# An audio tower with mixture of experts: ten expert tiles moved among the last batch's steps, with two tile tables

### What is the reference?

```python
def tower(x):                                   # x (8, 750, 192)
    h = relu(pw(conv7(x)) + b_pw); h = max_pool2(h)          # (8, 375, 192)
    h = layernorm(real(fft2(h))) * gamma + beta
    u = layernorm(h)
    q, k, v = silu(u @ Wq), silu(u @ Wk), silu(u @ Wv)       # 12 heads of 16
    a = (q @ k.T * decay) @ v * sigmoid(u @ Wg1 @ Wg2)
    h = h + layernorm(a @ Wo) * ln_w + ln_b
    u = layernorm(h)
    logits = u @ Wg + bg                        # 8 experts, top 2, softmax of the two
    for e in range(8):                          # W1 (192, 768), W2 (768, 192)
        h = h + gate[:, e:e+1] * (relu(u @ W1[e] + b1[e]) @ W2[e] + b2[e])
    return h
```

### What does the change do?

Ten tiles listed early.

The counts after six batches are summed while the last batch attends, and a first table lists the first ten complete tiles (counts rounded down). These ten run among the steps of the last batch's projection, norms and routing, written out in the order of each engine's queue. A second table lists the other 44, and the loop runs those. For this the first weights are loaded one stage earlier, the last batch's scores go to other buffers (`last_scores`), the last batch's PSUM tiles of the routing step to banks 1 and 7 (`place_of`), transposed rows and outputs of the tiles get one bank each where they had two, and the identity products of that stretch go. The scatter of the last batch is parted in two.

```diff
+EARLY = 10
+        last_scores = [t[0:CH, 0:NH * CH].rearrange("p (h n) -> p h n", h=NH)
+                       for t in (area[0], area[1], wide[:, 4 * S:4 * S + 2 * S_IN])]
...
+        def final(b):
+            return isinstance(b, int) and b == B - 1
+        def place_of(name, k, c):
+            at = {"o": (1, 7), "x2T": (1, 7), "lg": (1,), "rank": (7,)}[name][k]
+            return ps[at] if final(c) else bank("C", name, k)
...
             run(None, None, B - 1, B - 2, 1)
-            run(None, None, None, B - 1, 0)
...
         def tiles(eng, run):
-            for j in range(4):
-                run(j, j % 2, j // 2)
-            with eng.Fori(2, MAXTILES // 2 - 1) as jj:
+            with eng.Fori(EARLY // 2, MAXTILES // 2 - 1) as jj:
... SyncE
+                if final(b):
+                    sp.wait_ge(cosine_ps.sem, cosine_ps.count(B - 1))
+                    sp.wait_ge(av_ps.sem, av_ps.count(B - 2))
+                    load_w1(sp, range(1, E))
...
-                    sp.wait_ge(av_ps.sem, av_ps.count(B - 1))
-                    load_w1(sp, range(1, E))
-                    sp.dma_start(b2_rows, a["b2"].partition_broadcast(128)).then_inc(b2_in.sem, 16)
...
+            sp.wait_ge(table_sb.sem, table_sb.count(0))
+            sp.wait_ge(xT_ps.sem, xT_ps.count(B - 1))
+            sp.wait_ge(x2_sb.sem, x2_sb.count(B - 2))
+            load(0, 0, 0)
+            load(1, 1, 0)
+            sp.wait_ge(av_ps.sem, av_ps.count(B - 1))
+            sp.dma_start(b2_rows, a["b2"].partition_broadcast(128)).then_inc(b2_in.sem, 16)
+            load(2, 0, 1)
+            load(3, 1, 1)
+            sp.wait_ge(resid_sb.sem, resid_sb.count(B - 1))
+            sp.dma_start(total[(B - 1) * S:TOK, :].rearrange("(t p) d -> p t d", p=CH),
+                         resid[:, (B - 1) * NC_:NT, :]).then_inc(resid_late[1].sem, 16)
+            for j in range(4, 8):
+                load(j, j % 2, j // 2)
+            sp.wait_ge(fill_at_sb.sem, fill_at_sb.count(0))
+            fill_regions(sp, range(0, E // 2))
+            load(8, 0, 4)
+            load(9, 1, 4)
+            sp.wait_ge(table_sb.sem, table_sb.count(1))
             sp.wait_ge(scattered.sem, scattered.count(B - 1))
             sp.wait_ge(filled.sem, 16 * E)
             sp.wait_ge(empty_in.sem, empty_in.count(0))
             tiles(sp, load)
... GpSimd
-            pool.wait_ge(resid_out.sem, resid_out.count(B - 1))
+            pool.wait_ge(resid_out.sem, resid_out.count(B - 3))
+            inverse_std(B - 1, 2, cvar_sb, crstd_sb, 0)
+            inverse_std(B - 1, 3, cvar_sb, crstd_sb, 1)
+            for j in range(4):
+                send(j, j % 2, j // 2)
+            scatter(B - 1, (0,))
+            send(4, 0, 2)
+            scatter(B - 1, (1,))
+            for j in range(5, EARLY):
+                send(j, j % 2, j // 2)
+            for landed in resid_late:
+                pool.wait_ge(landed.sem, 16)
             tiles(pool, send)
... ScalarE
                     keep_gate(b, 0)
+                    act.wait_ge(table_sb.sem, table_sb.count(0))
+                    act.wait_ge(w1_in.sem, w1_in.count(0))
+                    act.wait_ge(b1_sb.sem, b1_sb.count(0))
+                    act.wait_ge(av_ps.sem, av_ps.count(B - 1, 0))
+                    weights(0, 0)
                     keep_gate(b, 1)
+                    act.wait_ge(av_ps.sem, av_ps.count(B - 1, 1))
+                    weights(1, 1)
...
+            row_tile(0, 0)
+            row_tile(1, 1)
+            hidden(0, 0)
+            weights(2, 0)
+            row_tile(2, 0)
+            norm_o(B - 1)
+            hidden(1, 1)
+            weights(3, 1)
+            row_tile(3, 1)
+            hidden(2, 0)
+            norm_x2(B - 1)
+            weights(4, 0)
+            row_tile(4, 0)
+            hidden(3, 1)
+            keep_x2T(B - 1, 0)
+            keep_x2T(B - 1, 1)
+            weights(5, 1)
+            row_tile(5, 1)
+            hidden(4, 0)
+            weights(6, 0)
+            row_tile(6, 0)
             act.wait_ge(fill_at_sb.sem, fill_at_sb.count(0))
             fill_regions(act, range(E // 2, E))
+            hidden(5, 1)
+            weights(7, 1)
+            row_tile(7, 1)
... VectorE
                     stats_r(c)
+                    tile_table(0)
                     decay_chunk(b, 0)
...
+            stats_o(B - 1)
+            destination(0, 0, 0)
+            destination(1, 1, 0)
+            hidden_rest(0, 0)
+            destination(2, 0, 1)
+            hidden_rest(1, 1)
+            destination(3, 1, 1)
+            dve.wait_ge(b2_in.sem, b2_in.count(0))
+            weigh(0, 0, 0)
+            scale_o(B - 1)
+            add_resid(B - 1)
+            stats_r(B - 1)
+            weigh(1, 1, 0)
+            hidden_rest(2, 0)
+            destination(4, 0, 2)
+            repeat_x2(B - 1)
+            weigh(2, 0, 1)
+            hidden_rest(3, 1)
+            destination(5, 1, 2)
+            choose(B - 1)
+            weigh(3, 1, 1)
+            hidden_rest(4, 0)
+            destination(6, 0, 3)
+            place(B - 1)
+            weigh(4, 0, 2)
+            hidden_rest(5, 1)
+            destination(7, 1, 3)
+            tile_table(1)
+            weigh(5, 1, 2)
+            for j in range(6, EARLY):
+                dve_tile(j, j % 2, j // 2)
             tiles(dve, dve_tile)
... TensorE
+            def totals(late):
+                if late:
+                    pe.wait_ge(counts_sb.sem, counts_sb.count(B - 1))
+                    pe.wait_ge(lg_sb.sem, lg_sb.count(B - 1))
+                else:
+                    pe.wait_ge(counts_sb.sem, counts_sb.count(B - 3))
+                    pe.wait_ge(y_sb.sem, y_sb.count(B - 1))
+                mm(ps[1][:, 0:E], ones[0:CH, :], counts[:, :], start=True, stop=True).then_inc(n_ps.sem, 1)
...
                     output(c, 1)
+                    bias_columns()
+                    totals(0)
                     queries(b, 0)
...
-                if c is not None and b is None:
-                    keep_clock(46)
...
-                if c is not None and b is None:
-                    keep_clock(5)
...
-            keep_clock(50)
...
+            rows_in(0, 0, 0)
+            output(B - 1, 0)
+            output(B - 1, 1)
+            rows_in(1, 1, 0)
             up(0, 0, 0)
+            tile_step(0, 0, 0)
+            tile_step(1, 1, 0)
+            tile_step(2, 0, 1)
+            transpose_x2(B - 1, 0)
+            transpose_x2(B - 1, 1)
+            up(4, 0, 2)
+            router(B - 1)
+            rows_in(5, 1, 2)
+            down(3, 1)
+            up(5, 1, 2)
+            rank(B - 1)
+            rows_in(6, 0, 3)
+            down(4, 0)
+            totals(1)
+            for j in range(5, EARLY):
+                if j == 8:
+                    pe.wait_ge(table_sb.sem, table_sb.count(1))
+                tile_step(j, j % 2, j // 2)
             tiles(pe, tile_step)
```

More of the change, by code:

```diff
@@ L214, in build @@
         tile_sum = sb("tile_sum", [CH, E])
+        early_past = sb("early_past", [128, EARLY, E])
+        early_step = sb("early_step", [128, EARLY, E])
+        step_of = sb("step_of", [128, E])
+        open_of = sb("open_of", [128, E])
+        taken = sb("taken", [128, E])
+        next_step = sb("next_step", [128, E])
+        late_j = sb("late_j", [128, MAXTILES])
         n_f = sb("n_f", [128, E])
@@ L355, in build @@
         resid_out = event("resid_out", 16)
+        resid_late = [event(f"resid_late{n}", 16) for n in range(2)]
         trash_out = event("trash_out", 16)
@@ L635, in decay_k, with scatter @@
                     .to_broadcast([CH, NC_ - 1, D]), ALU.mult).then_inc(k_dec_sb.sem, 1)
-            def scatter(c):
+            def scatter(c, choices=(0, 1)):
                 pool.wait_ge(slots_sb.sem, slots_sb.count(c))
-                apart(pool)
-                for k in range(2):
+                if final(c) and 0 in choices:
+                    nc.gpsimd.tensor_tensor(idle[0:1, 5:6], idle[0:1, 1:2], idle[0:1, 1:2], ALU.add)
+                elif 0 in choices:
+                    apart(pool)
+                for k in choices:
                     for i in range(NC_):
@@ L864, in norm_x2, with keep_b1, weights, row_tile @@
                 last.then_inc(x2_sb.sem, 1)
+            def keep_b1():
+                act.wait_ge(b1_ps.sem, b1_ps.count(0))
+                nc.scalar.activation(store[:, :, F + F // 2:W1_COLS],
+                                     ps[0][:, 0:E * FC].rearrange("p (e m) -> p e m", e=E),
+                                     ACT.Copy).then_inc(b1_sb.sem, 1)
+            def weights(j, p):
+                e = act.value_load(table[0:1, 0, ds(j, 1)], min_val=0, max_val=E - 1)
+                if begun(j - 2):
+                    act.wait_ge(hid_ps.sem, hid_ps.count(j - 2))
+                if begun(j - 2):
+                    act.wait_ge(hid_a.sem, hid_a.count(j - 2))
+                if begun(j - 2):
```

(121 more changed lines are left out.)

119 lines of the change are left out of this document (46 added, 73 removed).

### Where does the old version spend its time?

One profiled execution on the slowest core, in us unless ns is written; L12 is line 12 of the kernel. 1 busy time (PEld: TensorE's weight loads), 2 busy tenths in 40 slices (PEclk: granted clock), 3 DMA queues, 4 the chain that ended last, 5 costly groups with the idle time before them and its releaser, 6 DMA issues.

```text
span 676.2 us, 15586 instructions
## 1 busy us (share of the span) xinstructions
PE 608.4 (90%) x4649; PEld 502.4 (74%) x4650; DVE 356.3 (53%) x1259; ACT 282.2 (42%) x683; POOL 247.9 (37%) x340
## 2 busy tenths in 40 slices
PE   2888899898998999999989789999999999999981
PEld 1785657575675767757658679999999999999981
DVE  3465577877787777764553333444344443444440
ACT  2247254361634527144250114454454544545440
POOL 2022233626527173342625042334343343433431
PEclk9989899997999979799899699999999999999996
DMA  3411333121011210010104742332332323323224
GB/s 98 140 52 35 117 165 89 48 53 35 21 45 46 51 46 17 11 36 18 48 18 139 219 125 40 55 49 47 55 46 50 49 47 55 46 50 48 48 31 148
DMA packets 44990, 42.86 MB, mean 63 GB/s; under 512 B 15693, under 2 KB 41765, under 8 KB 44780
## 3 DMA queue, kind: packets, MB, share of 16 engines
q1 hardware_dynamic: 29436, 25.29, 13.4%
q0 software_dynamic: 14160, 16.53, 13.0%
q10 hardware_dynamic: 1360, 0.60, 0.4%
HBM read 27.24 MB, written 17.42 MB: 66 GB/s over the span
## 4 chain that ended last, share of the span: by engine, by line
PE 72%; POOL 8%; issue 7%; DVE 4%; ACT 3%; SPq 2%; DMA 2%; POOLq 0%; ACTq 0%; DVEq 0%
PE ps L1721 16%; PE ps L1704 11%; PE ps L1478 7%; PE ps L1709 7%; POOL routed L642 5%; PE ps L1437 5%; PE ps L1405 3%; PE ps L1504 3%; PE ps L1541 2%; PE ps L1420 2%; PE ps L1737 2%; PE ps L1456 2%; PE ps L1409 2%; POOL rstd L616 1%; PE ps L1375 1%
## 5 line engine op out<-in xcount | busy, mean ns | idle before, releaser
L1721 PE MATMUL ps<-w,wide 128*128 x648 | 116.7, 330 | 3.9 <-issue 1.9
L947 ACT ACTIVATE area<-store 128x1158 f32 x54 | 63.2, 1170 | 123.4 <-DVE wide L1338 122.0
L1721 PEld LDWEIGHTS ps<-w,wide 128*128 128x128 f32 x648 | 103.9, 190 | 9.7 <-issue 9.5
L684 POOL DMA_INDIRECT total<-wide,dest x54 | 84.2, 1560 | 25.4 <-issue 13.5
L1704 PE MATMUL ps<-wide,area 128*128 128x128 f32 x648 | 82.4, 278 | 0.0
L1704 PEld LDWEIGHTS ps<-wide,area 128*128 128x128 f32 x648 | 80.5, 194 | 0.1
L1355 DVE SCALAR_TENSOR_TENSOR wide<-ps,gate_of,x_area 128x192 f32<-128x192 f32 x54 | 22.6, 418 | 103.1 <-PE ps L1721 103.1
L613 POOL TENSOR_TENSOR minus<-fill,mv 125x3 f32<-125x3 f32 x32 | 11.9, 373 | 173.5 <-DVE mv L1010 173.4
L368 POOL TENSOR_TENSOR idle<-idle 1x1 f32<-1x1 f32 x62 | 11.3, 183 | 170.4 <-DVE wide L1355 138.3
L1338 DVE TENSOR_SCALAR wide<-ps,area 128x128 f32<-128x128 f32 x162 | 46.9, 345 | 39.4 <-issue 35.4
L642 POOL DMA_INDIRECT routed<-x,slots x48 | 59.2, 1233 | 17.5 <-issue 17.5
(11 more groups left out here) (184 smaller groups left out, 1059.0 us busy)
## 6 DMA issues: line engine op xcount, KB each, us to landing
x_area<-routed SPq DMA_DIRECT2D x54, 129.5 KB, 2.0
w<-in_w POOLq DMA_DIRECT2D x1, 4608.0 KB, 14.4
store<-in_w SPq DMA_DIRECT2D x8, 384.0 KB
x_area<-in_x SPq DMA_DIRECT2D x7, 375.0 KB
total<-resid SPq DMA_DIRECT2D x8, 281.2 KB
out_rows<-total SPq DMA_DIRECT2D x1, 2250.0 KB, 9.1
store<-in_w SPq DMA_DIRECT2D x16, 96.0 KB
x_area<-in_x SPq DMA_DIRECT2D x14, 72.0 KB
```

What stands on the lines that cost most here:

```text
L684: nc.gpsimd.indirect_dma_start(total, bass.IndirectOffsetOnAxis(ap=dest[p][:, 0:1], axis=0), yo[p][:, :], None, compute_op=ALU.add).then_i ...
L947: nc.scalar.activation(w1[p], store[:, ds(e, 1), :].rearrange("p o w -> p (o w)"), ACT.Copy).then_inc(w1_sb.sem, 1)
L1721: last = mm(ps[6 + p][:, 0:D], hid[p][:, m, :], w2[:, ds(e, 1), m, :].rearrange("p o d -> p (o d)"), start=(m == 0), stop=(m == FC - 1))
```

### How long did it take before?

| | |
|---|---|
| time, median of 3 runs | 683.43 us (680.92 to 684.13) |
| profiled execution, its own time | 678.08 us |
| its span | 676.2 us |
| mean granted TensorE clock | 0.954 |
| PE busy | 608.4 us (90%) |
| DVE, ACT, POOL busy | 356.3, 282.2, 247.9 us |
| chain that ended last, by engine | PE 72%, POOL 8%, issue 7%, DVE 4%, ACT 3% |

### Faster or slower?

The kernel now needs 3.9% less time.

| | before | after |
|---|---|---|
| time, median of 4 runs | 682.17 us (679.93 to 684.13) | 655.54 us (653.19 to 658.41) |
| profiled execution, its own time | 678.08 us | 655.58 us |
| its span | 676.2 us | 653.8 us |
| mean granted TensorE clock | 0.954 | 0.941 |

The ratio is 0.9612 with an interval of 0.9561 to 0.9664: faster by 26.6 us in the medians. The profiled execution of before lies some 4 us under its median and is the shortest on record of that kernel (its other executions took 678.46 to 686.33 us), so the two spans differ by 22.4 us only.

A forecast was written before the change was run, and what follows sets the result against it. The prediction took the last batch's chain as the bound where the change acts, TensorE afterwards. The eleventh tile's start gains 451.7 - 423 = 29 us, less 2 for unseen waits: 683.4 - 27 = 656 us, between 647 and 667.

The forecast's parts named there:

- The main cause: Between the attention's last product (363.04 us) and the first expert product (405.93): ten real tiles, 46.8 us, fill the hole.
- The forecast for this stretch: From the attention step's end to the eleventh tile's first products: tiles start at about 366 us, those products near 423.
- the last batch's chain: Ahead of the eleventh tile: outputs, transposes and router near 398 us, scatters and send near 411, rows near 420.
- the fear that each of its links would wait a whole tile step: Last batch's chain: some seven links x 4.7 us = 33 us on top of 423, about 687 us; slower 0.03.
- the fills in the way of rows: Ahead of the eleventh tile: region fills in the way on two queues, its rows arrive near 420 us.
- The step that failed: Last attention step: the first table costs VectorE some 3 us, so the tiles start at about 366 us.
- The step that was missing: Steady loop: 4.68 us a tile; single PSUM buffers for transposed rows and outputs should not slow the steady tiles.
- 29 us foretold at this point: Eleventh tile's first products: 451.7 us before, 423 after, a gain of 29 us.
- 2 us had been taken off for waits not seen: Whole kernel: 2 us off the 29 us gain for unseen waits, leaving 27 us.

### Why was the prediction right, and which of its steps were not?

**The main cause held.** Before, 88.21 us lay between the end of the last batch's attention and the eleventh tile's first products: 42.89 us ahead of the first tile's products, in which TensorE was busy for 25.7 us with products by the identity that stood in for work, and then ten tiles one after another. With those ten tiles among the last batch's steps the same stretch takes 60.33 us. That is 27.88 us won, and it is the main cause of the measured ratio of 0.961. The forecast for this stretch, 57 us (tiles from 366 us on, the eleventh tile's products at 423), was 3.3 us too low.

**What bounds that stretch was foretold wrongly.** The forecast let the last batch's chain decide: its rank products near 398 us, its scatters and their landing, the load of the eleventh tile's rows near 420. That chain kept its pace: the rank products began at 406.60 us, 30.7 us after the tiles' start, where 32 were foretold, and the scatters had landed at 423.3 us. So the fear that each of its links would wait a whole tile step did not come true. But it was not what the eleventh tile waited for: its rows were asked for at 426.16 us, when ScalarE was done with the ninth tile's rows in the same buffer, and TensorE took them up at 434.04 us without waiting. TensorE's waits from 376 to 436.3 us begin with these:

```profile
PE ps L1857 <- ACT wide L947: 5.2, 1, 5.2
PE ps L1873 <- DMA x_area<-routed: 1.5, 2, 0.8
```

The longest is for the sixth tile's ReLU, which stands behind four region fills on ScalarE's queue:

```profile
412.47 4.24 ACTq L521 DMA_DIRECT2D routed<-fill  x4
416.82 0.88 ACT L947 ACTIVATE wide<-ps,area 128x128 f32<-128x128 f32 x3 [8.40 <-issue]
```

Of ScalarE's 8.40 us the fills take 4.24; ahead of them it waits for the fills' addresses, which VectorE works out from the last batch's counts only at 411.51 us. TensorE then runs the tile's second products at the lower clock (4.21 us where 2.12 is usual). The forecast had the fills in the way of rows and not of a ReLU. With the four fills put behind this ReLU and between later tiles, it came in time; in the one execution traced, the longest of four, 3.56 us of waiting for rows took its place.

**The step that failed: the attention step.** The prediction had the first table cost VectorE "some 3 us in the attention step, so the tiles start at about 366". They start at 375.94. The table takes VectorE 4.2 us, but most of the delay is clock, which the sum put at nothing: from 352 to 375 us TensorE was granted 0.50, the lower of its two levels (1.2 and 2.4 GHz), after five waits that add up to 3.35 us between 345 and 353 us. With those waits filled by 14 identity products the clock stayed at 1.00 and the step took 29.98 instead of 39.87 us, so the fall of the clock costs 9.9 us; beside the 28.20 us of the kernel before, the added work costs 1.8. With the early load of the weights cut to a fraction (DMA share 0.11 instead of 0.96) the clock fell all the same, so the load is not needed for the fall. With the first table moved into an idle stretch of VectorE the waits still added up to 2.76 us and the clock fell too, so the table's place is not the whole cause.

What makes waits of this kind cost the clock stays open. In the kernel before, waits of 2.56 us in this step left it at 1.00; with nothing changed but one read of VectorE's in the later loop, waits of 2.57 us in the same code came with a clock of 0.53 from 349 to 356 us, and the step took 30.84 us instead of 28.20. So neither the sum of the waits nor the change decides it alone. What the traces do show: in the changed kernel and in its three variants that left the waits in (2.76 to 3.44 us) the clock fell in each of the four traces, for 20 us or more, and in the variant with the waits filled it did not fall there in its one. Why the clock stayed low for so much longer than 7 us, no run shows. The Trainium skill, TensorE: Matmul & The Clock Gate, section "A second HAM failure mode: psum-queue depth-cycling", tells of a kernel whose clock went back and forth because TensorE idled briefly and often between groups of products; this trace agrees in that the clock fell with no single wait longer than 0.96 us, and differs in that it fell once and stayed low.

**The step that was missing: the loop.** The prediction took the steady tile at 4.68 us for both kernels, the mean of steps of 4.53 and 4.87 us in turn, and only asked whether it would be slowed by giving the tiles' transposed rows and outputs one PSUM bank each instead of two. It became 4.53 us, which makes 7.26 us over 43 tiles. The cause is a side effect of splitting VectorE's tile function: the read of the expert's number from the table, which held VectorE 0.49 to 0.92 us ahead of each tile's ReLU, moved behind the ReLU. With that one line moved in the kernel before, every step took 4.53 us and the time was 671.93 us, a ratio of 0.988 (0.983 to 0.993). The single banks without the move gave steps of 4.53 and 4.73 us in turn. The rest of the change, the overlap with the clock that it cost, is thus worth a ratio of about 0.9612 / 0.9877 = 0.973, an estimate that takes the two effects as independent.

**The sum.** The eleventh tile's first products were foretold for 423 us and came at 436.27, 13.3 us late: some 10 from the tiles' late start and 3.3 from the stretch behind it. So of the 29 us foretold at this point the traces show 15.0 (451.25 - 436.27). The loop gave 7.3 us back that nobody had counted, and 2 us had been taken off for waits not seen. Beside that, the profiled execution of before, from which the marks were taken, lay some 4 us under the median of before, so the difference of the medians is 26.6 us where that of the spans is 22.4. The time of 655.54 us next to the 656 foretold is therefore in part luck, errors of opposite sign; what was right by its own reasons is the direction and the size of the main term, the hole that the ten tiles fill.

### What carries over to other kernels?

Real work put into a hole is worth what the hole was, less what its preparation does upstream. So look at the granted clock of the stretch ahead of the hole: here its fall cost 9.9 us of the 27.88 won, and a handful of stand-in products in the waits there (14, for 7.4 us of span in one run) may pay. A read of an index from SBUF belongs behind the work that does not need it. Work of another chain that is put on an in-order queue holds what stands behind it: here four fills, and the wait for their addresses, held a tile's ReLU. A wait that is taken away should be followed to the next one: in the trace with those fills spread, late rows came next.

### What did the runs show of the hardware that was not expected?

- TensorE's granted clock fell from 1.00 to 0.50 with no single wait over 0.96 us, after 3.35 us of waits spread over some 8 us, and stayed there for about 23 us although TensorE was busy 22.33 of 23.00 us.
- The same code with the same waits (2.56 and 2.57 us) kept the clock at 1.00 in one trace and fell to 0.50 in another, for some 7 us (mean 0.53). One trace of a kernel does not show whether such waits are harmless.
- The fall did not need DMA traffic: it came at a DMA share of 0.96, of 0.11 and, in the unchanged step, of 0.09, and stayed away at 0.95 when the waits were filled.
- A register read from a table in SBUF showed up on VectorE as 0.49 to 0.92 us of "issue" ahead of the next instruction, 25.5 us in the 170 us of the loop that were looked at.
